# The first attention of a hybrid block, feature-major in batches of 512 tokens with its routing inside

### What does this kernel compute?

```python
q = (x @ wq.T + bq).reshape(B, S, H, D).transpose(0, 2, 1, 3)      # 16 heads of 16
...
local_mask = jnp.abs(dist) <= LOCAL_WINDOW // 2                    # two tokens to each side
glob = (idx[:, None] == 0) | (idx[None, :] == 0)
attn_mask = local_mask | glob
scores = jnp.where(attn_mask[None, None], scores, NEG)
scores = scores + pos_bias[None, None]
scores = jnp.where(scores < GATING_THRESHOLD, NEG, scores)
probs = jax.nn.softmax(scores, axis=-1)
...
gate = jax.nn.softmax(xr @ Wg, axis=-1)
idx = jnp.argmax(gate, axis=1)
...
loc = jnp.sum((jnp.cumsum(onehot, axis=0) - 1) * onehot, axis=1)   # place in the expert's list
valid = loc < C                                                    # C = 512
```

### What does the change do?

`stage_a` is rewritten, and the routing half of `stage_moe` "m" moves into it; the expert half is `stage_experts`, with the same products as before. The stage works in 16 batches of 512 tokens, one sequence each, with features on the partitions. The products q times k for the offsets, token 0 as a key and token 0 as a query are laid side by side in `prod`, and matmuls with a matrix of zeros and ones (`sel_s`) sum them over the 16 features of a head. Four such matmuls write 32 output rows each, so that 128 partitions hold 8 pieces of 64 tokens times 16 heads. The softmax runs on 448 elements of each partition. Matmuls with `sel_p`, on 32 input rows each, spread the weights back to the features; VectorE and ScalarE multiply them with v, and GpSimd sums the seven products. The mean of v comes from the evacuation of v (`accum_out`). 18 steps are pipelined by hand: step s has the projections and scores of batch s, the context, residual and second layer norm of batch s-1, and the routing and scatter of batch s-2. The stage writes its result straight to `x2`. The experts' weights are loaded by the stage of the experts, which begins behind the barrier.

```diff
--- before.py
+++ after.py
@@ -93,513 +93,6 @@
 
 CH = 8
 CHUNKS = TILES // CH
...
-            def chunk(c, par):
-                s = SLOTS * par
-                dve.wait_ge(qk_ok, number(c, CH))
-                q = qkb[:, s + REACH:s + REACH + CH, 0:D]
-                for d in range(NOFF - 1):
-                    ch.then(nc.vector.tensor_tensor(prd[:, :, :], q, qkb[:, s + d:s + d + CH, D:], ALU.mult))
-                    ch.then(nc.vector.tensor_reduce(s6[:, :, d:d + 1], heads(prd[:, :, :]), AX.X, ALU.add))
-                    if d == 2:
-                        dve.wait_ge(pooled, 2 * c + 1)
...
-                for d in range(OLD):
-                    to = grp[0] if d == 0 else prd
-                    v = heads(xv[:, bass.ds(CH * c + d, CH), :])
-                    ch.then(nc.vector.tensor_tensor(heads(to[:, :, :]), v, e6[:, :, d:d + 1].to_broadcast([P, CH * HEADS, HD]), ALU.mult))
-                    if d > 0:
-                        add = nc.vector.tensor_tensor(grp[0][:, :, :], grp[0][:, :, :], prd[:, :, :], ALU.add)
-                        if d < OLD - 1:
-                            ch.then(add)
-                        else:
-                            add.then_inc(g_dve, 1)
...
+NB = BATCH
+BT = SEQ // P
+REACH = 2
+OFF = 2 * REACH + 1
+S_FIRST, S_MEAN, S_ROW = OFF, OFF + 1, OFF + 2
+SLOTS = OFF + 3
+PIECES = 8
+PT = SEQ // PIECES
+JG = PIECES // 2
+HEAD_ROWS = P // HD
+TAB = (4 * 32, 4 * P, P, PIECES, (OFF + 2) * PT)
+def stage_a(nc, x, wq, bq, wk, bk, wv, bv, wo, bo, tab, wg, tok, rows, out, taken, spare):
+    x_v = x.rearrange("(t p) n -> p t n", p=P)
+    o_v = out[0:N_TOK, :].rearrange("(t p) n -> p t n", p=P)
...
+            def sums(b, c):
+                pool.wait_ge(pv_act, 4 * b + 2 * c + 2)
+                wait(pool, o_ps, 2 * b)
+                ch.then(pool.tensor_tensor(pv[:, c, 0:2, :], pv[:, c, 0:2, :], pv[:, c, 2:4, :], ALU.add))
+                ch.then(pool.tensor_tensor(pv[:, c, 0:2, :], pv[:, c, 0:2, :], pv[:, c, 4:6, :], ALU.add))
+                ch.then(pool.tensor_tensor(pv[:, c, 0, :], pv[:, c, 0, :], pv[:, c, 1, :], ALU.add))
+                pool.tensor_tensor(cT[:, c, :], pv[:, c, 0, :], pv[:, c, 6, :], ALU.add).then_inc(ctx_ok, 1)
+            def scatter(b):
+                pool.wait_ge(routed, b + 1)
+                if b == 0:
+                    pool.wait_ge(zeroed, 16 * EXPERTS)
+                for t in range(BT * b, BT * b + BT):
+                    pool.indirect_dma_start(rows[:, :], bass.IndirectOffsetOnAxis(ap=slot[:, t:t + 1], axis=0), pay[:, t, :], None).then_inc(scattered, 16)
+            for s in range(NB + 2):
+                if live(s - 1):
+                    sums(s - 1, 0)
+                    sums(s - 1, 1)
+                if live(s - 2):
+                    scatter(s - 2)
+            pool.wait_ge(scattered, 16 * TILES)
...
+            def broad(b, f):
+                c, u = phases[f]
+                act.wait_ge(pv_dve, 4 * b + f + 1)
+                act.wait_ge(v_ok, 2 * b + 2)
+                for s, scale in ((S_FIRST, vT[:, b % 2, c, REACH:REACH + 1]), (S_MEAN, vsum[:, b % 2, c:c + 1])):
+                    last = A(by_piece(pv[:, c, s, :])[:, :, u, :], p_b[:, :, s * PT:(s + 1) * PT], ACT.Copy, scale=scale)
+                last.then_inc(pv_act, 1)
...
+            def products(b, c):
+                dve.wait_ge(first_ok, 2 * b + c + 1)
+                wait(dve, s_ps, b)
+                V.tensor_tensor(prod[:, c, 0:OFF, :], p_w[:, c, :].unsqueeze(1).to_broadcast([P, OFF, SEQ]),
+                                window(kT[:, c, :], 0, [[1, OFF], [1, SEQ]]), ALU.mult).then_inc(prod_ok, 1)
+            def context(b, f):
+                c, u = phases[f]
+                dve.wait_ge(pb_ps, 4 * b + f + 1)
+                dve.wait_ge(v_ok, 2 * b + 2)
+                wait(dve, ctx_ok, 2 * (b - 1) + c + 1)
+                v = vT[:, b % 2, c, :]
+                V.tensor_tensor(pv[:, c, 0:OFF, :].rearrange("p o (j u t) -> p j u o t", u=2, t=PT)[:, :, u],
+                                p_b[:, :, 0:OFF * PT].rearrange("p j (o t) -> p j o t", t=PT),
+                                window(v, u * PT, [[2 * PT, JG], [1, OFF], [1, PT]]), ALU.mult)
+                V.scalar_tensor_tensor(junk[:, :, :], p_b[:, :, S_ROW * PT:], 1.0, window(v, REACH + u * PT, [[2 * PT, JG], [1, PT]]),
+                                       ALU.mult, ALU.mult, accum_out=r0[:, c, u:u + 1]).then_inc(pv_dve, 1)
+            def first_token(b):
+                dve.wait_ge(pv_dve, 4 * b + 4)
+                dve.wait_ge(ctx_ok, 2 * b + 2)
+                V.tensor_tensor(cT[:, :, 0:1], r0[:, :, 0:1], r0[:, :, 1:2], ALU.add).then_inc(c0_ok, 1)
+            def scores(b):
+                dve.wait_ge(s_ps, b + 1)
+                ch.then(V.tensor_tensor(s7[:, :, :], p_s[:, 0:(OFF + 2) * PT].rearrange("p (o t) -> p o t", t=PT), band, ALU.add))
+                ch.mark(V.tensor_reduce(rw[:, 0:1], s7[:, OFF + 1, :], AX.X, ALU.max))
+                ch.then(V.tensor_reduce(one(mx), over(s7[:, 0:OFF + 1, :]), AX.X, ALU.max))
+                V.tensor_scalar(rp[:, :], piece_of, rw[:, 0:1], None, ALU.mult).then_inc(piece_ok, 1)
+                ch.mark(V.tensor_scalar(pT[:, S_MEAN, :], mx, 0.0, 1.0 / SEQ, ALU.is_lt, ALU.mult))
+                ch.then(V.tensor_scalar(den, mx, 0.0, None, ALU.max))
+                V.tensor_tensor(e6[:, :, :], s7[:, 0:OFF + 1, :], each(den), ALU.subtract).then_inc(e_in, 1)
...
+            def scores(b):
+                pe.wait_ge(row_ok, b + 1)
+                wait(pe, part_ok, b)
+                wait(pe, p_ok, b)
+                for n, (c, u) in enumerate(phases):
+                    if u == 0:
+                        pe.wait_ge(prod_ok, 2 * b + c + 1)
+                    for j in range(JG):
+                        tokens = slice((2 * j + u) * PT, (2 * j + u + 1) * PT)
+                        last = mm(p_s[32 * j:32 * j + 32, 0:(OFF + 2) * PT], sel_s[:, n * 32:(n + 1) * 32], prod[:, c, :, tokens],
+                                  start=n == 0, stop=n == 3, skip_group_check=True)
+                last.then_inc(s_ps, 1)
+            def row_max(b):
+                pe.wait_ge(piece_ok, b + 1)
+                mm(p_s[:, 0:PIECES], same_head, rp[:, :], start=True, stop=True).then_inc(max_ps, 1)
+            def row_sum(b):
+                pe.wait_ge(part_ok, b + 1)
+                mm(p_s[:, 0:1], same_head, rw[:, 4:5], start=True, stop=True).then_inc(sum_ps, 1)
+            def broad(b, f):
+                c, u = phases[f]
+                pe.wait_ge(p_ok, b + 1)
+                wait(pe, pv_act, 4 * b + f)
+                for j in range(JG):
+                    at = slice(32 * j, 32 * j + 32)
+                    last = mm(p_b[:, j, :], sel_p[at, f * P:(f + 1) * P], pT[at, :, :].rearrange("p o t -> p (o t)"), start=True, stop=True)
+                last.then_inc(pb_ps, 1)
...
+            for s in range(NB + 2):
+                if live(s - 2):
+                    turned2(s - 2)
+                if live(s - 1):
+                    broad(s - 1, 0)
+                if live(s):
+                    keys(s)
+                if live(s - 2):
+                    logits(s - 2)
+                if live(s - 1):
+                    broad(s - 1, 1)
+                if live(s):
+                    values(s)
+                    queries(s)
+                if live(s - 1):
+                    broad(s - 1, 2)
+                if live(s - 2):
+                    count(s - 2)
+                if live(s - 1):
+                    broad(s - 1, 3)
+                if live(s):
+                    scores(s)
+                if live(s + 1):
+                    turned1(s + 1)
+                if live(s):
+                    row_max(s)
+                if live(s - 1):
+                    answers_(s - 1, 0)
+                if live(s):
+                    row_sum(s)
+                if live(s - 1):
+                    answers_(s - 1, 1)
...
-    stage_a(nc, rows_of(x), *a, band_bias, first_bias, x1)
-    stage_moe(nc, "m", x1, *ffn, tok, rows, x2, zero_rows=True, skip=False)
+    tok, attn = tables
+    wg, w1, w2 = ffn
+    with nc.sbuf_tensor("taken", [P, EXPERTS, ET], F32) as taken, nc.sbuf_tensor("spare", [P, 2, EXPERTS, ET], F32) as spare:
+        stage_a(nc, rows_of(x), *a, attn, wg, tok, rows, x2, taken, spare)
+        stage_experts(nc, "m", w1, w2, rows, x2, taken, spare, skip=False)
```

### What does the profiler show before the change?

How to read it: one execution, slowest core, us unless ns; L and a number is a source line. 1 busy time by engine, 2 the same in 40 slices (tenths; PEclk the granted TensorE clock), 3 DMA queues, 4 the chain that set the end, 5 groups by cost and what they waited for, 6 DMA issues and landing times. The chain is left out here.

```text
span 3237.6 us, 45295 instructions
## 1 busy us (share of the span) xinstructions
PE 2576.5 (80%) x14125; PEld 1699.4 (52%) x14125; DVE 1758.7 (54%) x3288; ACT 884.8 (27%) x1566; POOL 972.9 (30%) x542
## 2 busy tenths in 40 slices
PE   1866656644659999976599999999998867899998
PEld 1544434433546666643255555555555457566666
DVE  6499999996442222227456656665665436222221
ACT  0222222210441100101044444444444445001110
POOL 0156666663261111110342333233232016111111
PEclk6978787776659999988599999999999865899999
DMA  3000000000752332232845565655556045223331
GB/s 141 1 0 27 33 32 36 29 26 14 278 207 78 117 117 94 105 102 85 130 88 99 95 104 104 98 95 95 104 98 99 28 169 194 84 99 112 111 113 47
DMA packets 221324, 298.54 MB, mean 92 GB/s; under 512 B 20573, under 2 KB 195709, under 8 KB 218186
## 3 DMA queue, kind: packets, MB, share of 16 engines
q1 hardware_dynamic: 202122, 253.54, 31.8%
q0 software_dynamic: 12448, 32.64, 2.8%
q10 hardware_dynamic: 6688, 11.54, 1.0%
HBM read 197.09 MB, written 101.07 MB: 92 GB/s over the span
## 5 line engine op out<-in xcount | busy, mean ns | idle before, releaser
L1567 DVE TENSOR_REDUCE b_mneg<-b_p_s 128x512 f32 (+7 forms) x1024 | 430.9, 483 | 56.5 <-PE b_p_s L1741 48.9
L1439 ACT ACTIVATE b_pt<-b_p_t 128x512 f32<-128x512 f32 (+1 forms) x512 | 342.7, 704 | 316.5 <-PE b_p_t L1753 315.4
L1740 PE MATMUL b_p_s<-b_ks,b_qs 96*128 x1024 | 251.2, 312 | 23.3 <-DMA b_ks<-parts 20.0
L1752 PE MATMUL b_p_t<-b_qs,b_ks 99*128 x1024 | 238.2, 304 | 27.0 <-DVE b_xr L1529 12.1
L542 PE MATMUL a_p_c<-a_ident,a_grp 128*128 128x128 f32 x512 | 80.9, 314 | 213.5 <-DVE a_grp L440 213.5
L1079 PE MATMUL n_p_y<-n_w,n_hT 128*128 128x256 f32 x1024 | 225.0, 380 | 1.6 <-issue 0.8
L1079 PE MATMUL m_p_y<-m_w,m_hT 128*128 128x256 f32 x1024 | 225.0, 380 | 1.5 <-issue 0.8
L1070 PE MATMUL n_p_h<-n_xeT,n_w 128*128 128x512 f32 x512 | 224.0, 596 | 0.9 <-DVE n_xeT L964 0.9
L1070 PE MATMUL m_p_h<-m_xeT,m_w 128*128 128x512 f32 x512 | 224.0, 596 | 0.9 <-DVE m_xeT L964 0.9
L1079 PEld LDWEIGHTS n_p_y<-n_w,n_hT 128*128 128x128 f32 x1024 | 193.2, 190 | 31.0 <-issue 5.3
L1079 PEld LDWEIGHTS m_p_y<-m_w,m_hT 128*128 128x128 f32 x1024 | 193.2, 190 | 30.9 <-issue 5.3
(11 more groups left out here) (414 smaller groups left out, 4900.7 us busy)
## 6 DMA issues: line engine op xcount, KB each, us to landing
m_w<-in_L_ffn_w SPq DMA_DIRECT2D x32, 1024.0 KB, 8.6
n_w<-in_L_ffn_w SPq DMA_DIRECT2D x32, 1024.0 KB, 8.3
parts<-b_qp SPq DMA_DIRECT2D x16, 1536.0 KB, 6.0
b_qs<-parts SPq DMA_DIRECT2D x192, 128.0 KB, 4.5
b_ks<-parts SPq DMA_DIRECT2D x192, 128.0 KB, 7.4
rows<-m_ye ACTq DMA_DIRECT2D x16, 520.0 KB, 16.2
m_xe<-rows SPq DMA_DIRECT2D x16, 520.0 KB, 3.6
n_xe<-rows SPq DMA_DIRECT2D x16, 520.0 KB, 3.6
```

What stands on the lines that cost most here:

```text
L1439: nc.scalar.activation(pt[:, g, lo:hi], p_t[:, :, :].rearrange("p a n -> p (a n)")[:, lo:hi], ACT.Exp).then_inc(exp_ev, 1)
L1567: red = lambda i, src: V.tensor_reduce(to(i), src, AX.X, ALU.max, negate=True)
L1740: mm(p_s[:, m, lo:hi], query(i), keys(i), start=True, stop=False, skip_group_check=True)
L1752: mm(p_t[:, bank, lo:lo + SEQ - j * P], key(j), queries(j), start=True, stop=False, skip_group_check=True)
```

### How fast was the old version?

| what | value |
|---|---|
| time, median of 3 | 3230.7 us (3229.79 to 3235.12) |
| span of the profiled execution | 3237.6 us |
| busy over the span | PE 80%, DVE 54%, ACT 27%, POOL 30% |
| 150 to 250 us | DVE 97.64 us busy, PE 62.99, POOL 56.05, granted clock 0.83 |
| 350 to 450 us | DVE 96.95 us busy, PE 47.73, POOL 69.89, granted clock 0.76 |
| 550 to 650 us | DVE 94.82 us busy, PE 63.69, POOL 61.60, granted clock 0.78 |
| 1050 to 1100 us (experts) | PE 50.00 us busy, granted clock 1.00 |

### What did the forecast say?

VectorE was taken to bound the old attention; in the new steps TensorE and VectorE alternate. Start 40, first step 25, fifteen steps 720, last two 42, weights 12: 839 us against 973, gain about 134, so 3100 us, range 3015 to 3195.

### Faster or slower?

Slower: a run takes 0.67% more time than it did.

The changed kernel took 3256.72 us (median of 4 runs, 3252.37 to 3258.16) against 3232.91 us before: a ratio of 1.0067 with a 95% interval of 1.0052 to 1.0081, so 0.7% slower.

A forecast was written before the change was run, and what follows sets the result against it.

The forecast's parts named there:

- The work of the engines: One step of 512 tokens: VectorE 29 us before contention; TensorE some 34 us, over 40 at a granted clock near 0.8.
- The added 8 us of VectorE for its contention with GpSimd: In each step, VectorE and GpSimd's 6144-element sums slow one another while both run, so 8 us is added to VectorE's 29.
- Neither hides the other: I estimate 48 us a step: TensorE and VectorE alternate inside a step and the first token waits for GpSimd: 48 us a step, fifteen full steps 720.
- The 142 us of routing, which now hides inside the steps: The 142 us of routing behind the attention stage is removed as separate time, with 4.6 us of VectorE routing a step.
- The granted clock: TensorE in a step: 34 us of work becomes over 40 at a granted clock near 0.8.
- The ends: Around the fifteen full steps: start 40 us, first step 25, last two 42, loading the first experts' weights 12.
- The way to the other side that I named: Row-tiled broadcasts run one after another at low clock, step chain reaches 60 us, kernel 3,278 us; chance of slower 0.11.

### Why was the prediction wrong?

I had predicted 3100 us, with 3015 to 3195 as the range, and the kernel took 3256.7 against 3232.9 before. The main cause is the length of a step: 56.9 us, where I had 48. Each of the 18 steps is one chain over TensorE, VectorE, ScalarE and GpSimd in a fixed order, in which they wait for one another, and the routing that was moved into the steps lies in that chain. With the routing back in its own stage and the new attention kept, a step took 46.8 us and the kernel 3207.4 us: fused, the routing costs 10 us a step, or 150 us in fifteen steps, and 41 us behind them, where its own stage took 142 us. With the routing fused and only two calls moved in the order of ScalarE and VectorE, a step took 50.4 us and the kernel 3153.4 us, 103 us less for the same instructions. The smaller part of that, 26 us, came with the routing's exponential alone, moved ahead on ScalarE; the rest came when VectorE's softmax weights were also put ahead of the residual, where it had waited for the output products.

- **The work of the engines** was right. I had 29 us of VectorE in a step, and it is 28 to 30, term by term too: 5.65 us for the two products (5.7) and 7.6 for the four contexts (7.5). I had some 34 us of TensorE, over 40 at a low clock, and it is 35 to 37.
- **The added 8 us of VectorE for its contention with GpSimd** was wrong. The 1280- and 2560-element products read one operand from PSUM, and took 1.5 and 2.8 us with GpSimd at work or not. Only small operations between two SBUF tiles were held: I estimate 0.8 us a step from the means of two of them (0.65 and 0.45 us from 150 to 850 us, where they take 0.17 alone). With the exponential moved ahead on ScalarE it was 4 to 5 us a step, since VectorE then came to them while GpSimd summed. So the 8 us stood for something that was not there, and by luck covered a part of the waits that I had left out.
- **"Neither hides the other: I estimate 48 us a step"** is the step that failed. The 48 was set above VectorE's 37 us and TensorE's 40 by judgement, and not found by a walk along the chain. Fifteen steps took 853 us, not 720: 133 of the 153 us by which I missed the start of the expert products. The rest of the sum was sized about right: with the two calls moved and TensorE kept busy by unread products as well, a step took 48.1 us and the kernel 3113.0 us. VectorE waited 6.3 us for a 0.26 us exponential placed behind a copy and a table load, and 3.4 and 4.7 us for output products; TensorE was idle for 7.6, 4.4 and 5.5 us.
- **"The 142 us of routing, which now hides inside the steps"** is the second half of the same mistake. An engine with idle time hides work only if that work isn't ahead of what the chain needs next. Here the places of the tokens in the experts' lists stood ahead of the scores, and the turn of the second layer norm ahead of the first broadcast, which had its weights 4.4 us before.
- **The granted clock** I had near 0.8; it was 0.77. But what I charged as more TensorE work was time on the chain: after the idle gaps the output products and turns ran at 1.2 GHz (a granted clock of 0.50 from 552.8 to 557.0 us, behind 4.4 us of idleness), and with TensorE kept busy by products that nobody reads the clock was 0.96, the step 51.5 us and the kernel 3171.1 us. The Trainium skill ("TensorE: Matmul & The Clock Gate", "HAM oscillation — how this bites in real kernels") tells of a kernel in which the wait between two bursts of matmuls sends TensorE back to its low clock every time. There it waits for a transfer and here for other engines; this trace agrees, with 2.07 us for products that take 1.13 at the full clock.
- **The ends.** The last two steps took 61 us (I had 42), and the experts started 20 us behind the last scatter (12), with 5.0 us of waiting for their weights in it. What is left for the start and the first step is 58 us (65). The last two steps have little to overlap with, and the whole chain of the routing shows in them.
- **The way to the other side that I named**, a chain inside the step of 60 us, is what came, at 57. But I had put the row-tiled broadcasts at its root, and these were quick: four of 32 rows and 512 columns took 1.14 us together at the full clock and 2.09 at the low one.

It stays open how far the attention alone could go. Its own step of 46.8 us still has waits in it, and no run took those away. The two calls moved gave 6.5 us a step, the clock held up by 64 unread products a step gave 5.4, and the calls with 40 such products gave 8.8. How much of the difference the two parts share, and how much is the smaller number of products (a clock of 0.90 and not 0.96), stays open. So does what the move on VectorE gives by itself.

### What carries over to other kernels?

When a loop is rewritten as a software pipeline over several engines, its period isn't the busiest engine's time plus an allowance. Walk one step in each engine's own order, and ask of each wait whether what it waits for stands behind something unrelated. Work moved into such a loop is hidden only where the chain doesn't pass through it; put it behind what the next engine needs. And a step with gaps on TensorE like those here, of 4 to 8 us, pays twice, since the products behind the gap ran at the low clock.

### What did the hardware show that I hadn't expected?

- Four float32 products with 32 input rows each and 512 columns took 1.14 us; a full product of 512 columns takes about 0.87 us (the first expert layer's 512 records, two to a product, were busy for 224.0 us), so one after another they would take 3.5 us: they overlap about threefold. The Trainium skill ("TensorE: Matmul & The Clock Gate", "Why this matters for your kernels") gives 3.07 times for four such tiles, and this trace agrees. The 16 score products (32 output columns, 448 columns streamed) took 4.9 us, against an estimated 12 one after another, from the same 0.87.
- With the routing's exponential moved ahead on ScalarE, VectorE operations on four elements took 2.0 and 2.3 us instead of 0.17 while GpSimd added 1024-element rows, and ended with them; TENSOR_SCALAR and TENSOR_TENSOR between SBUF tiles were held so, TENSOR_REDUCE was not, and products that read one operand from PSUM were not (2.83 us beside GpSimd's sums, 2.82 without). The Trainium skill ("SBUF — State Buffer", "Who interferes with whom") has this as a pair of ports that the two engines share and that one of them takes for a whole instruction; TENSOR_SCALAR and a TENSOR_TENSOR with both inputs in SBUF are among the instructions that want it, and the reduction on this chip never does. The trace agrees. A held instruction counts as busy: VectorE's busy time rose from 1485 to 1541 us with that one call moved.
